# Attention scores of two heads at a time on the two 64-row halves of TensorE's array, with the causal mask added last

**Profiler page.** The page is one execution under the profiler, slowest core; times in us unless marked ns, Lnnn a source line. Parts: engine busy times, 40 slices in busy tenths (PEclk is TensorE's granted clock), DMA queues, the critical chain, the costliest instruction groups (busy, mean ns, idle before and its releaser), DMA issues. The chain is left out here.

```text
span 1968.3 us, 46401 instructions
## 1 busy us (share of the span) xinstructions
PE 1517.0 (77%) x17224; PEld 1179.1 (60%) x17224; DVE 1228.4 (62%) x3152; ACT 837.3 (43%) x1941; POOL 400.9 (20%) x331
## 2 busy tenths in 40 slices
PE   6787784686253533589999989899899899999995
PEld 3564554585133332157777767777777677777784
DVE  1536445222847674368778767777777777787765
ACT  1212220110323411256656656566566556556652
POOL 0000000110231243331232223123123212312302
PEclk8878876555566756589999999999999999999997
DMA  1000000213000000000000000000000000000001
GB/s 42 21 3 11 13 2 12 46 36 115 8 1 1 0 0 0 0 1 1 1 3 1 1 3 1 3 1 2 3 1 1 3 1 1 3 1 1 1 2 43
DMA packets 30685, 19.44 MB, mean 10 GB/s; under 512 B 18624, under 2 KB 28768, under 8 KB 30304
## 3 DMA queue, kind: packets, MB, share of 16 engines
q1 hardware_dynamic: 26304, 13.99, 2.8%
q10 hardware_dynamic: 4128, 2.10, 0.4%
HBM read 12.15 MB, written 2.10 MB: 7 GB/s over the span
## 5 line engine op out<-in xcount | busy, mean ns | idle before, releaser
L1486 PEld LDWEIGHTS aps<-fs_tok,PTs 128*128 128x128 f32 x2560 | 343.8, 195 | 107.8 <-issue 56.7
L1308 ACT ACTIVATE Pm<-aps,nmx 128x128 f32<-128x128 f32 (+3 forms) x512 | 269.9, 527 | 211.8 <-DVE nmx L1396 204.3
L1486 PE MATMUL aps<-fs_tok,PTs 128*128 128x64 f32 x2560 | 352.5, 269 | 4.8 <-DVE PTs L1367 1.9
L1228 POOL TENSOR_TENSOR fl_tok<-fl_tok,rb 128x512 f32<-128x512 f32 x128 | 162.5, 1269 | 740.7 <-DVE rb L1342 740.7
L1396 DVE TENSOR_REDUCE nmx<-aps 128x1 f32<-128x128 f32 (+3 forms) x512 | 246.6, 484 | 102.6 <-PE aps L1465 96.7
L1449 PE MATMUL aps<-wqkvT,azT 128*128 128x512 f32 x384 | 218.8, 654 | 47.1 <-ACT azT L1246 26.0
L1473 PE MATMUL aps<-ident,Pm 128*128 128x128 f32 x1280 | 230.9, 279 | 16.4 <-ACT Pm L1308 14.2
L1462 PE MATMUL aps<-kTh,qTh 128*128 128x128 f16 (+3 forms) x512 | 155.3, 303 | 41.5 <-ACT Pm L1308 25.6
L1473 PEld LDWEIGHTS aps<-ident,Pm 128*128 128x128 f32 x1280 | 157.0, 144 | 34.1 <-ACT Pm L1308 24.4
L1367 DVE COPY PTs<-aps 128x128 f32<-128x128 f32 (+2 forms) x384 | 159.7, 416 | 13.3 <-PE aps L1473 12.2
L1465 PE MATMUL aps<-kTl,qTh 128*128 128x128 f16 (+3 forms) x512 | 155.2, 303 | 0.0
(11 more groups left out here) (233 smaller groups left out, 2613.4 us busy)
## 6 DMA issues: line engine op xcount, KB each, us to landing
band<-in_fir_z SPq DMA_DIRECT2D x8, 512.0 KB, 4.3
out_x<-v_tok ACTq DMA_DIRECT2D x2, 1024.0 KB, 5.1
wqkvT<-in_wqkvT SPq DMA_DIRECT2D x1, 1536.0 KB, 6.6
v_tok<-in_x SPq DMA_DIRECT2D x2, 512.0 KB, 4.1
fs_tok<-in_x SPq DMA_DIRECT2D x2, 512.0 KB, 4.8
x_all<-vrev SPq DMA_DIRECT2D x4, 256.0 KB, 3.1
x_all<-vrev SPq DMA_DIRECT2D x4, 192.0 KB, 3.5
woT<-in_woT SPq DMA_DIRECT2D x1, 512.0 KB, 7.5
```

The costliest lines, as they stand in the source:

```text
L1228: nc.gpsimd.tensor_tensor(ra[:, n], ra[:, n], rb[:, n % 2], ALU.add).then_inc(add_done.sem, 1)
L1308: nc.scalar.activation(Pm[:, u % 4, 0:w], S_BANK[u % UNITS % 3][:, 0:w], ACT.Exp, bias=nmx[:, u % 4:u % 4 + 1], accum_out=rs[:, h % 2, i:i ...
L1486: last = nc.tensor.matmul(O_BANK[h % 2][:, DH * i:DH * i + DH], PT_[:, u % 4, j * P:(j + 1) * P], V[:, h // HH % 2, j, c0:c0 + DH], start= ...
```

**Old kernel.**

| what | value |
|---|---|
| time, median of three runs (range) | 1971.15 us (1966.12 to 1973.38) |
| the profiled execution's own time, its span | 1970.31 us, 1968.3 us |
| TensorE busy (matmul) over the span | 1517.0 us, 77% |
| VectorE busy | 1228.4 us, 62% |
| ScalarE busy | 837.3 us, 43% |
| GpSimd busy | 400.9 us, 20% |
| mean granted TensorE clock | 0.842 |

**Computes.**

```python
    q = _rope(_rmsnorm(q, q_norm_w), cos, sin)
    k = _rope(_rmsnorm(k, k_norm_w), cos, sin)
    scale = D ** (-0.5)
    attn = jnp.einsum('bhtd,bhsd->bhts', q, k) * scale
    causal = jnp.tril(jnp.ones((T, T), dtype=bool))
    attn = jnp.where(causal, attn, -jnp.inf)
    attn = jax.nn.softmax(attn.astype(jnp.float32), axis=-1).astype(q.dtype)
    out = jnp.einsum('bhts,bhsd->bhtd', attn, v)
    out = out.transpose(0, 2, 1, 3).reshape(B, T, H * D)
    return jnp.einsum('bte,ce->btc', out, wo)
```

**Patch.** The units are put in the order head 0, head 1, head 0, head 1 of a pair for each block of queries. q is stored like k, two heads on the two halves of the partitions, with no zeros; the two clearing operations on GpSimd and the two-part copies and subtractions of q are gone. The scores of both heads of a pair are issued together: high by high of both, low by high of both, high by low of both, each on 64 rows of the array and into a PSUM bank of its own, then the mask's product (all 128 rows) for each. The pair waits for the exponential of the unit two before its first. The outputs of a pair share one bank, and the normalisation of the outputs is one operation of a pair; the output transposes and products use the pair's own bank.

```diff
-        qTh = sb("qTh", [P, 2, HH, L], F16)
-        qTl = sb("qTl", [P, 2, HH, L], F16)
+        qTh = sb("qTh", [P, 2, HH // 2, L], F16)
+        qTl = sb("qTl", [P, 2, HH // 2, L], F16)
         nmx = sb("nmx", [P, 4])
-        rs = sb("rs", [P, 2, T4])
+        rs = sb("rs", [P, 2, 2, T4])
...
-        OT_BANK = O_BANK[1]
-
-        z0 = ctx.enter_context(nc.semaphore("z0"))
...
-        rs_done = signal("rs_done", HA)
-        o_done = signal("mo_done", HA)
+        rs_done = signal("rs_done", HA // 2)
+        o_done = signal("mo_done", HA // 2)
...
+        LATE = 12
+        PU = 2 * T4
+        UN = [(u // PU, u % 2, u % PU // 2) for u in range(UNITS + LATE)]
+
+        def bank(u):
+            return S_BANK[(0, 2)[u % 2] if u % UNITS >= UNITS - 2 else u % UNITS % 3]
...
+        def out_of(u, after, more):
+
+            return u >= PU + after and (u - after) % PU == 0 and ((u - after) // PU - 1 < HA // 2 or more)
...
-            nc.gpsimd.memset(qTh[:], 0.0).then_inc(z0, 1)
-            nc.gpsimd.memset(qTl[:], 0.0).then_inc(z0, 1)
...
-                    if m == "k":
-                        nc.scalar.activation(kTh[:, g, :, ts], src, ACT.Copy).then_inc(hi_done.sem, 1)
-                    else:
-                        nc.scalar.activation(qTh[0:DH, g, 0::2, ts], src[0:DH], ACT.Copy)
-                        nc.scalar.activation(qTh[DH:P, g, 1::2, ts], src[DH:P], ACT.Copy).then_inc(hi_done.sem, 1)
+                    nc.scalar.activation((kTh if m == "k" else qTh)[:, g, :, ts], src, ACT.Copy).then_inc(hi_done.sem, 1)
...
-            def widest_out(it, h):
-                u = T4 * h + T4 - 1
+                nc.scalar.activation(OT[:, g % 2, :], O_BANK[g % 2][:], ACT.Copy).then_inc(ot_done.sem, 1)
+
+            def widest_out(it, u):
                 act.wait_ge(pt_ps.sem, pt_ps.at(it, u + 1))
-                act.wait_ge(o_ps.sem, o_ps.at(it, u - 2))
+                if u >= 4:
+                    act.wait_ge(o_ps.sem, o_ps.at(it, u - 3))
...
-                    if i == 1 and h and (h - 1 < HA or more):
-                        widest_out(it, h - 1)
+                    if u >= 2 and UN[u - 2][2] == T4 - 1 and (u - 2 < UNITS or more):
+                        widest_out(it, u - 2)
                     if u < UNITS or more:
                         act.wait_ge(max_done.sem, max_done.at(it, u + 1))
-                        if u >= 3:
-                            act.wait_ge(pt_ps.sem, pt_ps.at(it, u - 2))
-                        if i == 0 and h >= 2:
-                            act.wait_ge(o_done.sem, o_done.at(it, h - 1))
-                        nc.scalar.activation(Pm[:, u % 4, 0:w], S_BANK[u % UNITS % 3][:, 0:w], ACT.Exp, bias=nmx[:, u % 4:u % 4 + 1],
-                                             accum_out=rs[:, h % 2, i:i + 1]).then_inc(p_done.sem, 1)
-                    if i == 0 and h % 2 and h >= 3:
-                        ot(it, h // 2 - 1)
+                        if u >= 4:
+                            act.wait_ge(pt_ps.sem, pt_ps.at(it, u - 3))
+                        if i == 0 and a == 0 and g >= 2:
+                            act.wait_ge(o_done.sem, o_done.at(it, g - 1))
+                        nc.scalar.activation(Pm[:, u % 4, 0:w], bank(u)[:, 0:w], ACT.Exp, bias=nmx[:, u % 4:u % 4 + 1],
+                                             accum_out=rs[:, g % 2, a, i:i + 1]).then_inc(p_done.sem, 1)
+                    if out_of(u, 5, more):
+                        ot(it, g - 1)
...
-                    if m == "k":
-                        nc.vector.tensor_tensor(kTl[:, g, :, ts], src, kTh[:, g, :, ts], ALU.subtract).then_inc(lo_done.sem, 1)
-                    else:
-                        nc.vector.tensor_tensor(qTl[0:DH, g, 0::2, ts], src[0:DH], qTh[0:DH, g, 0::2, ts], ALU.subtract)
-                        nc.vector.tensor_tensor(qTl[DH:P, g, 1::2, ts], src[DH:P], qTh[DH:P, g, 1::2, ts], ALU.subtract).then_inc(lo_done.sem, 1)
+                    hi, lo = (kTh, kTl) if m == "k" else (qTh, qTl)
+                    nc.vector.tensor_tensor(lo[:, g, :, ts], src, hi[:, g, :, ts], ALU.subtract).then_inc(lo_done.sem, 1)
...
+            def inverse_sums(it, g):
+                dve.wait_ge(p_done.sem, p_done.at(it, PU * g + PU))
+                sums = rs[:, g % 2].rearrange("p a t -> p (a t)")
+                nc.vector.reciprocal(sums, sums).then_inc(rs_done.sem, 1)
+
+            def o_out(it, g):
+                dve.wait_ge(rs_done.sem, rs_done.at(it, g + 1))
+                dve.wait_ge(o_ps.sem, o_ps.at(it, PU * g + PU))
+                if g >= 2:
+                    dve.wait_ge(ot_ps.sem, ot_ps.at(it, g - 1))
+                nc.vector.tensor_tensor(O[:, g % 2].rearrange("p t (a c) -> p a t c", a=2), O_BANK[g % 2][:].rearrange("p (a t c) -> p a t c", a=2, t=T4),
+                                        rs[:, g % 2].unsqueeze(3).broadcast_to([P, 2, T4, DH]), ALU.mult).then_inc(o_done.sem, 1)
...
+                    if out_of(u, 2, more):
+                        inverse_sums(it, g - 1)
+                    if out_of(u, 4, more):
+                        o_out(it, g - 1)
+                    if out_of(u, 9, more):
+                        add(it, g - 2)
...
             def scores(it, u):
-                h, i = UN[u]
-                g, hh = h // HH % 2, h % HH
+                g, _, i = UN[u]
+                half, n = g // T4 % 2, g % T4
                 w = P * (i + 1)
                 ts = slice(i * P, i * P + P)
-
-                if u == UNITS:
-                    pe.wait_ge(p_done.sem, p_done.at(it, u))
-                elif u >= 3:
-                    pe.wait_ge(p_done.sem, p_done.at(it, u - 2))
-                dst = S_BANK[u % UNITS % 3]
-                nc.tensor.matmul(dst[:, 0:w], qTh[:, g, hh, ts], kTh[:, g, hh // 2, 0:w], start=True, stop=False)
-                nc.tensor.matmul(dst[:, 0:w], qTl[:, g, hh, ts], kTh[:, g, hh // 2, 0:w], start=False, stop=False)
-                nc.tensor.matmul(dst[:, w - P:w], K["identb"][:], K["maskb"][:], start=False, stop=False, skip_group_check=True)
-                nc.tensor.matmul(dst[:, 0:w], qTh[:, g, hh, ts], kTl[:, g, hh // 2, 0:w], start=False, stop=True).then_inc(s_ps.sem, 1)
+                if u >= 2:
+                    pe.wait_ge(p_done.sem, p_done.at(it, u - 1))
+                heads = [(bank(u + a), slice(DH * a, DH * a + DH)) for a in range(2)]
+                for dst, q in heads:
+                    nc.tensor.matmul(dst[:, 0:w], qTh[q, half, n, ts], kTh[q, half, n, 0:w], start=True, stop=False)
+                for dst, q in heads:
+                    nc.tensor.matmul(dst[:, 0:w], qTl[q, half, n, ts], kTh[q, half, n, 0:w], start=False, stop=False)
+                for dst, q in heads:
+                    nc.tensor.matmul(dst[:, 0:w], qTh[q, half, n, ts], kTl[q, half, n, 0:w], start=False, stop=True)
+                for dst, q in heads:
+                    nc.tensor.matmul(dst[:, w - P:w], K["identb"][:], K["maskb"][:], start=False, stop=True, skip_group_check=True).then_inc(s_ps.sem, 1)
...
             def values(it, u):
-                h, i = UN[u]
+                g, a, i = UN[u]
                 sem, value = transposed(it, u)
                 pe.wait_ge(sem, value)
-                if i == 0 and h >= 2:
-                    pe.wait_ge(o_done.sem, o_done.at(it, h - 1))
-                if i == 0 and h % 2 and h >= 3:
-                    pe.wait_ge(x_done.sem, x_done.at(it, h // 2))
-                c0 = DH * (h % HH)
+                if i == 0 and a == 0 and g >= 2:
+                    pe.wait_ge(x_done.sem, x_done.at(it, g - 1))
+                c0 = 2 * DH * (g % T4) + DH * a
+                d0 = DH * (T4 * a + i)
                 for j in range(i + 1):
-                    last = nc.tensor.matmul(O_BANK[h % 2][:, DH * i:DH * i + DH], PT_[:, u % 4, j * P:(j + 1) * P], V[:, h // HH % 2, j, c0:c0 + DH],
+                    last = nc.tensor.matmul(O_BANK[g % 2][:, d0:d0 + DH], PT_[:, u % 4, j * P:(j + 1) * P], V[:, g // T4 % 2, j, c0:c0 + DH],
...
-                    if live:
+                    if u % 2 == 0 and live:
                         scores(it, u)
...
+                    g = UN[u][0]
+                    if out_of(u, 5, more):
+                        out_pair(it, g - 1)
+                    if out_of(u, 7, more):
+                        out_product(it, g - 1)
```

More of the change, by code:

```diff
@@ L1189, in attention_phase @@
         block = ctx.enter_context(nc.Block())
+        LATE = 12
[3 more added lines that the diff above has]
+            return S_BANK[(0, 2)[u % 2] if u % UNITS >= UNITS - 2 else u % UNITS % 3]
         def transposed(it, u):
-            h, i = UN[u]
-            return (pt_done[1].sem, pt_done[1].at(it, h + 1)) if i == T4 - 1 else (pt_done[0].sem, pt_done[0].at(it, (T4 - 1) * h + i + 1))
-        LATE = 8
-        UN = [(u // T4, u % T4) for u in range(UNITS + LATE)]
+            g, a, i = UN[u]
```

(67 more changed lines are left out.)

1 line of the change is left out of this document (removed).

**Outcome.** New time over old: 0.974, so faster.

The changed kernel takes 1920.95 us (median of four runs, 1914.73 to 1929.12) against 1968.63 us for the kernel before, by the runs made beside it; the ratio is 0.974 (95% interval 0.970 to 0.978). The forecast was 1926 us.

What follows compares the result with a forecast made beforehand. TensorE was taken to set the attention loop's time (busy 183.5 of 200 us). 19 us before the loop plus 26 us in it (102 less 44 and 32) made 45 us: 1971 - 45 = 1926 us, range 1870 to 1990.

Steps and rivals of the forecast that it cites:

- Before the loop: Prologue of attention: dropping the wait for GpSimd's clearing saves about 14 us, one-part q copy and subtraction 5 us; together 19.
- Side by side: Scores in the loop: both heads' products run in parallel, halving 0.40 us a unit to 0.20 over 512 units, gaining 102 us.
- Changing between half and full rows: Scores in the loop: array may drain twice a pair, costing up to 87 us; half taken as estimate, 44 us.
- The order by pairs: Loop: a pair's scores wait for the exponential of only two units back; 0.25 us for half the pairs, costing 32 us.
- The wait that the prediction named: Loop: scores waiting for the exponential two units back, behind projections, squares and exponentials; 0.25 us for half the pairs, 32 us.
- off the path: Loop: VectorE and ScalarE shed q's second-part copies and subtractions, claimed not to set the time; no gain counted.
- -26 for the loop: Attention loop: 102 us gained side by side, less 44 us of drains and 32 us of waits, gives 26 us saved.
- That the halves do not overlap: Rival, loop: no gain, 44 us drains and 32 us waits less 19 us before it, 2028 us; slower given 0.20.
- That the gain comes from the new order and not from the halves: Follow-up's rival, loop: order and joined operations gain, halves only pay their switching; full rows then 1930 to 1945 us; no chance given.

**Why the prediction came out right, and which of its terms did not.**

**The main cause.** TensorE sets the pace of the attention loop, and the two heads' products of the scores now run side by side on the two halves of the array. With every product of the changed kernel made over 128 rows and nothing else touched, the kernel took 1972.5 us and a ratio of 0.998 to the kernel before (0.994 to 1.002); the change has 0.974 (0.970 to 0.978). So the half rows are worth 47 us (36 to 58 by the two intervals), about the whole of the measured gain of 48. What else the change does comes out even: 19 us won ahead of the loop and what q in one part saves inside it pay for the new order.

**Before the loop: forecast 19 us, measured 19.** The prediction took two waits off: all engines stood waiting for GpSimd's two clearing operations of 6.92 us, and q's copy and subtraction in two parts cost 1.3 us more than k's in each of four places. Both hold. From the start of the clearing to ScalarE's first copy 13.9 us passed, and from that copy to the first scores the time fell from 70.5 to 65.1 us, 5.4. That the first scores came just 18.9 us earlier is closer than one trace against another can be, as the layers ahead end up to 14 us apart from run to run. With the clearing alone put back the kernel took 1928.4 us and a ratio of 0.981 (0.975 to 0.986), 13 us more than without, in an interval that overlaps that of the change.

**Side by side: forecast 102 us, measured 90.** The mechanism held. The prediction took a product's cost from the distance between starts (0.21 us for 512 columns) and let it halve. The starts did exactly that: two products of 64 rows hold TensorE as long as one of 128. With both heads' products forced onto the same half the loop from first to last scores grew from 1040 to 1131 us, 90 us. By the starts the second head's three products alone give 107 us. Part of it was lost again where TensorE takes up the products with the values: TensorE now stood waiting for VectorE's copies of the transposed probabilities, 13.2 us between 850 and 1800 us against none with all products over 128 rows, and the distances in front of them add up to 175 us over the loop against 157.

**Changing between half and full rows: forecast 44 us, measured 44.** The prediction priced it by half of a matmul's way through the array, twice a pair; that half was a guess, and that it came out is luck. The trace shows 0.09 to 0.10 us more in front of the first product of 128 rows and as much in front of the next product of 64 rows, 0.19 us a pair and 49 us in all. Both heads on one half, against all products over 128 rows, made the loop 44 us longer. With the mask's product moved to the middle, so that each pair changes rows twice as often, the loop took 54 us more and the ratio rose to 1.003. The Trainium skill, TensorEngine Tiling (Array Packing), section Tiling Modes, says that changing the mode drains the engine while switching tiles within a mode does not, and that different tiles work in parallel; the trace agrees that the change costs (0.09 to 0.10 us each way) and that products on the two halves run in parallel (two in 0.39 us, where one took 0.38). That the engine empties wholly is not shown: the mask started 0.31 us after products of 512 columns whose recorded length is 0.38 us.

**The order by pairs: forecast 32 us, measured 59; it named the wrong wait.** The prediction read the cost from the tighter wait of the scores for the exponential. With the new order and its joined outputs, products over 128 rows and q handled in two parts as before, the loop took 1136 us against 1077, and the whole kernel 2035 us. The wait that the prediction named did not grow (23 us of it before, 24 in that run, between 850 and 1800 us). Others came: the two blocks of equal width now follow each other, so two copies of 512 columns fall to ScalarE close behind each other, and TensorE's products with the values waited for them 25 us in that stretch, where in the kernel before no matmul stood idle for them; the waits for the subtraction of k grew from 11 to 20 us. By the distances between starts, 50 of the 59 us lie in front of the products with the values (178 in place of 127 us over the loop). What the order costs with q in one part was measured only together with that saving: all products over 128 rows, q in one part, took 1086 us of loop, 9 us more than the kernel before.

**The two-part copies "off the path": this step failed.** The prediction said that shedding the second part of q's copy and subtraction would be off the path, worth nothing in the loop; TensorE was the busiest engine there. In the pair order the loop took 1136 us with them and 1086 us without, both with products of 128 rows: 50 us. In the trace ScalarE makes both parts of q's copy (0.59 us each) and only then the copy of transposed probabilities that TensorE waits for (0.84 us idle); an engine that is busy 60% of the time can still be the one that its neighbour waits for at that moment. By the distances between starts, 24 of the 50 us lie at the products with the values and the rest in small amounts elsewhere. What the second parts cost in the old order was not tried, nor ScalarE's and VectorE's apart.

**So the sum held because errors cancelled, which is luck.** From first to last scores, in us: 1077 before; +59 by the order and the joined outputs; -50 by q in one part; -46 by half rows (-90 side by side, +44 switching); 1040 after. The prediction had -26 for the loop and it was -37: it left out 50 of gain and 27 of cost, and put the net of the half rows at 58 in place of 46. The 59 and the 50 hold for this sequence of steps; taken in another order they could split otherwise, and only their net, 9 us of cost against a forecast of 32, does not depend on it. Each step is a difference of two single traces; the same loop traced twice took 1040 and 1043 us.

**What falls of the rivals.** That the halves do not overlap, which would have given 2028 us, is near what the kernel shows that forces both heads onto one half: 2015 us. The changed kernel is 90 us of loop away from that, so this rival is ruled out. That the gain comes from the new order and not from the halves is ruled out by the 2035 us of that order with full rows. The clock is a smaller part, not settled: TensorE stood at its lower level (1.2 GHz) for 38 us of the loop with the half rows and for 69 us with all products over 128 rows, which is at most 15 of the 46 us.

**What to carry to other kernels.**

When the contraction is only half the array's rows, two products on the two halves, into two banks, cost the time of one; but every passage between half and full rows costs some 0.1 us, so put all products of full rows behind (or ahead of) the whole group of half rows, for the gain here (90 us) is only twice the toll (44 us) and one more passage each way uses up the rest (54 us). Price a change of order apart from the saving that it enables, by a kernel that has the order without the saving. And before calling an operation off the path, look at what stands behind it in its engine's queue and who waits for that.

**What the runs showed of the hardware that was not expected.**

Products on different halves of the array did not keep to the order in which the kernel writes them. With the second head's three products written behind the first head's three, its first product still started together with the first head's first (two of 512 columns in 0.40 us from 1418.02 us, the next two from 1418.25), and the loop took 1044 us in place of 1040 (the same loop as the latter took 1043 us in another trace). With the heads written in turn the two starts lay 0.010 us apart, with their products alternating 0.003 us. The Trainium skill, TensorE: Matmul & The Clock Gate, Part 3 on packing small matmuls, states that matmuls are in program order in start and end and are never reordered; in this trace the starts are not, and the measured length of the loop, which leaves no room for two more products a pair (69 us in all), goes with the trace. The trace does not show the order in which the instructions reached the engine; that the build of the kernel had already changed it is not excluded, though the 0.010 us in place of 0.003 speak against one and the same order. On the same half the products do keep apart: there the distance of two starts is a whole product's (0.11 us for 256 columns).

The toll of changing rows does not depend on the width of the products: between the third products and the mask 0.15, 0.21, 0.26 and 0.31 us passed for 128, 256, 384 and 512 columns, and 0.06, 0.11, 0.16 and 0.22 us from the last product of the kernel before to what followed it (medians of 14 to 28 each between 1000 and 1240 us): 0.09 to 0.10 us more at each width.
